# Spreading row norms over the partitions: matmuls with an identity replaced by VectorE block transposes and GpSimd broadcasts

## The diff under test

The matmuls that spread norms are gone. GpSimd writes a pair's norms into the first column of cleared 32-wide blocks, VectorE transposes 32x32 blocks so that the norms of 32 tokens lie along one partition, and GpSimd copies each of the four such partitions over all 128 with `partition_broadcast`. The same is done once for the own rows. In the last pair the last tile of the state update is placed behind the pair's last product. The PSUM ring of the own rows loses the bank of the spread norms.

```diff
@@ TensorE
-        def spread_norms(q):
-            ...
-            for n, c in enumerate(chunks_of(q)):
-                mm = pe.matmul(norm_bank(q)[:, n * P:(n + 1) * P], norm[:, c:c + 1].broadcast_to((P, P)), ident_r[:], start=n == 0,
-                               stop=True, skip_group_check=True)
-            mm.then_inc(norms_spread, 1)
...
             multiply(q, bank_x, A12, k_rows(2))
-            if q + 1 < PAIRS:
-                spread_norms(q + 1)
...
-            add_to_state(last_b, range(1, KT))
+            behind = KT - 1 if q == PAIRS - 1 else KT
+            add_to_state(last_b, range(1, behind))
...
             multiply(q, bank_z, A22, of_t(T4), start=False)
+            if behind < KT:
+                add_to_state(last_b, range(behind, KT))
...
-        for t in range(TT):
-            mm = pe.matmul(bank(("n", 0))[:, t * P:(t + 1) * P], rms_own[:, t:t + 1].broadcast_to((P, P)), ident[:], start=t == 0,
-                           stop=True, skip_group_check=True)
-        mm.then_inc(row_spread, 1)
@@ VectorE
+        def turn_norms(q):
+
+            dve.wait_ge(norm_ready, q)
+            if q > 2:
+                dve.wait_ge(norms_spread, BLOCKS * (q - 2))
+            dve.transpose(norm_rows[:, q % 2].rearrange("p c t -> p (c t)"), norm[:, q % 2].rearrange("p c t -> p (c t)")).then_inc(norms_turned, 1)
+
         def scale_x(q):
 
             wait_x(dve, q)
-            dve.wait_ge(norms_spread, q)
+            dve.wait_ge(norms_spread, BLOCKS * q)
             raw = x_raw[:, q % X_SLOTS]
-            norms = norm_bank(q)[:, 0:2 * P].rearrange("p (c t) -> p c t", c=2).unsqueeze(2).broadcast_to((P, 2, KT, P))
+            norms = norm_spread[:].unsqueeze(2).broadcast_to((P, 2, KT, P))
...
         for q in range(1, PAIRS):
...
                 if SUMMED_IN[m] == q:
                     sum_of_mat(m)
+            if q + 2 < PAIRS:
+                turn_norms(q + 2)
+        dve.wait_ge(rms_own_ready, 1)
+        dve.transpose(rms_own_rows[:].rearrange("p c t -> p (c t)"), rms_own[:].rearrange("p c t -> p (c t)")).then_inc(rms_own_turned, 1)
...
-        dve.tensor_copy(rms_row[:], bank(("n", 0))[:]).then_inc(rms_row_ready, 1)
-        dve.wait_ge(rms_row_ready, 1)
+        dve.wait_ge(rms_row_ready, BLOCKS)
@@ GpSimd
-            pool.tensor_scalar(norm[:, cols], rms[:, cols], NORM_FLOOR, None, ALU.max).then_inc(norm_ready, 1)
+            if q == 1:
+                pool.wait_ge(blocks_cleared, 2)
+            elif q > 2:
+                pool.wait_ge(norms_turned, q - 2)
+            pool.tensor_scalar(norm[:, q % 2, :, 0], rms[:, cols], NORM_FLOOR, None, ALU.max).then_inc(norm_ready, 1)
...
+        def spread_norms(q):
+
+            pool.wait_ge(norms_turned, q)
+            if q > 1:
+                pool.wait_ge(x_scaled, q - 1)
+            for n in range(BLOCKS):
+                tokens = slice(n * BLOCK, (n + 1) * BLOCK)
+                pool.partition_broadcast(norm_spread[:, :, tokens], norm_rows[n * BLOCK:n * BLOCK + 1, q % 2], P).then_inc(norms_spread, 1)
+                pool.wait_ge(norms_spread, BLOCKS * (q - 1) + n + 1)
...
             for n in range(4):
                 pool.tensor_copy(w_t[:, 0, n], t_raw[:, n]).then_inc(thi_ready, 1)
-
-        pool.tensor_copy(ident_r[:], ident[:]).then_inc(ident_ready, 1)
+                if n == 1:
+                    pool.wait_ge(thi_ready, 2)
+                    spread_norms(1)
...
         for q in range(2, PAIRS):
             norms_of(q)
+            pool.wait_ge(rest_ready, q)
+            spread_norms(q)
...
-        pool.tensor_tensor(rms_own[:], ssq_own[:], minus_half[:], ALU.pow).then_inc(rms_own_ready, 1)
+        pool.tensor_tensor(rms_own[:, :, 0], ssq_own[:], minus_half[:], ALU.pow).then_inc(rms_own_ready, 1)
+        pool.wait_ge(rms_own_turned, 1)
+        pool.wait_ge(abs_done, PIECES)
+        for n in range(BLOCKS):
+            pool.partition_broadcast(rms_row[:].rearrange("p (c t) -> p c t", c=TT)[:, :, n * BLOCK:(n + 1) * BLOCK],
+                                     rms_own_rows[n * BLOCK:n * BLOCK + 1], P).then_inc(rms_row_ready, 1)
+            pool.wait_ge(rms_row_ready, n + 1)
```

More of the change, by code:

```diff
@@ L45 @@
 LATE_SLOTS = 2
+BLOCK = 32
+BLOCKS = P // BLOCK
 XO, WQ, WG, WP = 0, 2, 4, 6
@@ L88 @@
 ORDER_COLUMNS = {use: n + 1 for n, use in enumerate(BY_COLUMNS)}
-OWN_RING = [("n", 0)] + OWNED
-ORDER_OWN = {use: n for n, use in enumerate(OWN_RING)}
+ORDER_OWN = {use: n + 1 for n, use in enumerate(OWNED)}
 PRODUCTS = ("P1", "P2", "P6", "P7", "P5", "P3", "P4")
@@ L211, in build @@
     minus_one = sb("minus_one", [P, 2], F32)
-    norm = sb("norm", [P, PREFIX], F32R)
+    norm = sb("norm", [P, 2, 2, BLOCK], F32)
+    norm_rows = sb("norm_rows", [P, 2, 2, BLOCK], F32)
+    norm_spread = sb("norm_spread", [P, 2, P], F32)
     rest = sb("rest", [P, PREFIX], F32)
-    ident_r = sb("ident_r", [P, P], F32R)
     ssq = sb("ssq", [P, PREFIX], F32)
@@ L217, in build @@
     ssq_own = sb("ssq_own", [P, TT], F32)
-    rms_own = sb("rms_own", [P, TT], F32)
+    rms_own = sb("rms_own", [P, TT, BLOCK], F32)
+    rms_own_rows = sb("rms_own_rows", [P, TT, BLOCK], F32)
     asum = sb("asum", [P, PIECES], F32)
@@ L324, in bank_y @@
         return work[1] if q % 2 else work[3]
-    def norm_bank(q):
-        return bank_y(q)
     def slot32(use):
@@ L358, in build @@
     traw_ready, thi_ready, tlo_ready = sem("traw_ready"), sem("thi_ready"), sem("tlo_ready")
-    norm_ready, rest_ready, norms_spread, inverse_ready, ident_ready = (sem(n) for n in ("norm_ready", "rest_ready", "norms_spread", "inverse_ready", "ident_ready"))
+    norm_ready, rest_ready, norms_turned, norms_spread, inverse_ready = (
+        sem(n) for n in ("norm_ready", "rest_ready", "norms_turned", "norms_spread", "inverse_ready"))
     x_scaled, combined = sem("x_scaled"), sem("combined")
@@ L366, in build @@
     whi_ready, wlo_ready, latehi_ready, latelo_ready = (sem(n) for n in ("whi_ready", "wlo_ready", "latehi_ready", "latelo_ready"))
-    ssq_own_ready, ms_own_ready, rms_own_ready, row_spread, rms_row_ready = (
-        sem(n) for n in ("ssq_own_ready", "ms_own_ready", "rms_own_ready", "row_spread", "rms_row_ready"))
+    ssq_own_ready, ms_own_ready, rms_own_ready, rms_own_turned, rms_row_ready, blocks_cleared = (
+        sem(n) for n in ("ssq_own_ready", "ms_own_ready", "rms_own_ready", "rms_own_turned", "rms_row_ready", "blocks_cleared"))
     bank_full, bank_read, bank_scaled, function_done = (sem(n) for n in ("bank_full", "bank_read", "bank_scaled", "function_done"))
@@ L395, in wait_bank_read @@
     def wait_bank_read(engine, use):
-        if use[0] == "n":
-            engine.wait_ge(rms_row_ready, 1)
-        elif scaled(use):
+        if scaled(use):
             engine.wait_ge(bank_scaled, ORDER_COLUMNS[use])
@@ L520, in free_bank @@
             n = ORDER_OWN[use]
-            if n == 0:
-                pe.wait_ge(quarter_silu, quarter(PAIRS - 2, V_A))
-            elif n == 1:
+            if n == 1:
                 pe.wait_ge(quarter_added, added(PAIRS - 1, K_A))
@@ L528, in free_bank @@
                 pe.wait_ge(quarter_added, added(PAIRS - 1, K_B))
+            elif n == 4:
+                pe.wait_ge(quarter_silu, quarter(PAIRS - 2, V_A))
             else:
-                wait_bank_read(pe, OWN_RING[n - 4])
+                wait_bank_read(pe, OWNED[n - 5])
         def early(kind, n, k, parts):
@@ L689, in _ @@
         add_to_state(1)
-        spread_norms(1)
         project("pv", V_, b)
@@ L695, in _ @@
             pair(q)
-        pe.wait_ge(rms_own_ready, 1)
-        free_bank(("n", 0))
-        for t in range(TT):
-            mm = pe.matmul(bank(("n", 0))[:, t * P:(t + 1) * P], rms_own[:, t:t + 1].broadcast_to((P, P)), ident[:], start=t == 0,
-                           stop=True, skip_group_check=True)
-        mm.then_inc(row_spread, 1)
         pe.wait_ge(latelo_ready, WQ)
@@ L946, in function_of @@
                     act.wait_ge(*((rms_own_ready, 1) if kind == "v" else (rms_ready, 1 if n < FIRST else 2)))
-                    norms = rms_own if kind == "v" else rms
-                    act.activation(slot32(use), bank(use)[:], ACT.Silu, scale=norms[:, n:n + 1]).then_inc(bank_read, 1)
+                    norm_of = rms_own[:, n, 0:1] if kind == "v" else rms[:, n:n + 1]
+                    act.activation(slot32(use), bank(use)[:], ACT.Silu, scale=norm_of).then_inc(bank_read, 1)
                     act.wait_ge(bank_read, ORDER_ROWS[use])
@@ L1365, in _ @@
         dve.memset(minus_one[:], -1.0).then_inc(consts_ready, 1)
+        dve.memset(norm[:], 0.0).then_inc(blocks_cleared, 1)
+        dve.memset(rms_own[:], 0.0).then_inc(blocks_cleared, 1)
         for k in range(KT):
@@ L1373, in _ @@
         low_part(PLAIN[1])
+        turn_norms(1)
         for n in range(2):
@@ L1383, in _ @@
         low_t(3)
+        turn_norms(2)
         for q in range(1, PAIRS):
@@ L1416, in _ @@
         low_part(quarters(PAIRS - 1)[K_B])
```

(12 more changed lines are left out.)

## The computation

```python
def rms_norm(x):
    eps = jnp.asarray(jnp.finfo(x.dtype).eps, x.dtype)
    return x * jax.lax.rsqrt(jnp.mean(x * x, axis=-1, keepdims=True) + eps)

xn = rms_norm(x)
q = jax.nn.silu(jnp.einsum('bnd,od->bno', xn, Wq))
k = jax.nn.silu(jnp.einsum('bnd,od->bno', xn, Wk))
v = jax.nn.silu(jnp.einsum('bnd,od->bno', xn, Wv))
g = jax.nn.sigmoid(jnp.einsum('bnd,od->bno', xn, Wg))
o = la_kernel(q, k, v, BS) * g          # causal, kv state = sum of k^T v over earlier tokens
x = _layernorm(x + jnp.einsum('bnd,od->bno', o, Wp), axis=-1)
x = _layernorm(x + _L0_ffn_ref(x, L0_ffn_W_up, L0_ffn_W_gate, L0_ffn_W_down), axis=-1)
```

## The kernel as it stood

| what | value |
|---|---|
| median of 3 runs (lowest to highest) | 391.87 us (391.67 to 391.92) |
| the profiled execution's own time | 392.01 us |
| its span on the slowest core (all cores) | 390.3 us (389.4 to 390.3) |
| TensorE busy | 383.7 us, 98% |
| VectorE / ScalarE / GpSimd busy | 280.4 us, 72% / 235.7 us, 60% / 109.3 us, 28% |
| granted TensorE clock, mean of each core | 0.996 to 1.000 |
| chain that ended last | TensorE 94%, VectorE 2%, all others 4% |
| spreading matmuls of the pairs (L576) | 22, of 222 to 274 ns each in the records |
| spreading matmuls of the own rows (L700) | 8, 0.89 us in the chain |
| GpSimd loads of configuration at the all-reduces | 2 at L1690 and 2 at the L1649 that follows, for each of the two all-reduces; 2 at L1696 |

### Profiler output for the unedited kernel

The page is one execution under the profiler, slowest core; times in us unless marked ns, Lnnn a source line. Parts: engine busy times, 40 slices in busy tenths (PEclk is TensorE's granted clock), DMA queues, the critical chain, the costliest instruction groups (busy, mean ns, idle before and its releaser), DMA issues.

```text
span 390.3 us, 5651 instructions; the slowest of 8 cores (389.4 to 390.3 us)
## 1 busy us (share of the span) xinstructions
PE 383.7 (98%) x2070; PEld 314.2 (81%) x2070; DVE 280.4 (72%) x396; ACT 235.7 (60%) x406; POOL 109.3 (28%) x123
## 2 busy tenths in 40 slices
PE   8999999999999999999999999999999999999994
PEld 7888888888888888888888888888888878878543
DVE  3546994669889877789885768987765776666753
ACT  5579588787778688867667646453310675566300
POOL 1077922304314313054001000000696229200011
PEclk9999999999999999999999999999999999999999
DMA  7999622801756516033172561440000000000011
GB/s 208 293 272 304 218 79 83 246 25 55 217 151 225 163 49 222 2 95 120 55 181 89 169 210 55 147 176 2 0 0 2 2 2 2 2 0 2 2 44 64
DMA packets 12411, 41.25 MB, mean 106 GB/s; under 512 B 1376, under 2 KB 1632, under 8 KB 12256
## 3 DMA queue, kind: packets, MB, share of 16 engines
q1 hardware_dynamic: 12240, 40.83, 33.5%
q10 hardware_dynamic: 144, 0.07, 0.1%
HBM read 39.85 MB, written 1.05 MB: 105 GB/s over the span
## 4 chain that ended last, share of the span: by engine, by line
PE 94%; DVE 2%; issue 1%; DMA 1%; ACT 1%; POOL 0%; POOLq 0%; SPq 0%
PE work L515 46%; PE state L515 24%; PE state L797 9%; PE work L767 4%; PE work L535 3%; PE state L535 3%; PE work L797 2%; PE state L760 1%; DMA raw_vk<-w_vk 1%; PE work L733 1%; DVE stats L1612 1%; DVE y L1609 1%; PE work L576 0%; POOL rstd L1731 0%; DVE y L1624 0%
## 5 line engine op out<-in xcount | busy, mean ns | idle before, releaser
L515 PE MATMUL state<-kv_parts 128*128 128x512 f32 x336 | 83.2, 391 | 0.0
L515 PEld LDWEIGHTS state<-kv_parts 128*128 128x128 f32 x336 | 62.4, 188 | 12.6
L1265 DVE TENSOR_TENSOR kv_parts<-t,kv_parts 128x512 fp32r<-128x512 f32 x56 | 44.3, 796 | 23.6 <-ACT kv_parts L980 17.5
L973 ACT ACTIVATE t<-t,rest 128x512 f32<-128x512 f32 x33 | 23.8, 720 | 22.4 <-DVE t L1324 22.4
L515 PE MATMUL work<-w_t,x_odd 128*128 128x512 f32 x144 | 35.6, 389 | 0.0
L1649 POOL TENSOR_SCALAR ssq<-ssq 128x2 f32<-128x2 f32 (+1 forms) x13 | 5.9, 456 | 101.4 <-ACT rows L998 87.4
L515 PE MATMUL work<-w_kv,x_even 128*128 128x512 f32 x138 | 33.5, 390 | 0.0
L515 PEld LDWEIGHTS work<-w_t,x_odd 128*128 128x128 f32 x144 | 27.0, 188 | 5.6
L515 PEld LDWEIGHTS work<-w_kv,x_even 128*128 128x128 f32 x138 | 25.8, 188 | 5.3
L515 PE MATMUL work<-w_t,x_even 128*128 128x512 f32 x120 | 29.6, 389 | 0.0
L1704 POOL TENSOR_TENSOR s_codes<-codes 128x512 fp8e4<-128x512 fp8e4 x7 | 9.5, 1356 | 68.5 <-DVE sT L1265 57.1
(11 more groups left out here) (198 smaller groups left out, 796.9 us busy)
## 6 DMA issues: line engine op xcount, KB each, us to landing
rows<-x_rows SPq DMA_DIRECT2D x14, 512.0 KB, 7.0
x_raw<-x_pairs SPq DMA_DIRECT2D x12, 512.0 KB, 7.8
stage_r<-w_ffn SPq DMA_DIRECT2D x10, 512.0 KB, 7.9
stage_e<-w_ffn SPq DMA_DIRECT2D x8, 512.0 KB, 6.3
stage_s<-w_ffn SPq DMA_DIRECT2D x8, 512.0 KB, 6.3
late<-w_late SPq DMA_DIRECT2D x6, 512.0 KB, 5.9
stage_c<-w_ffn SPq DMA_DIRECT2D x6, 512.0 KB, 4.6
raw_vk<-w_vk SPq DMA_DIRECT2D x8, 256.0 KB, 6.9
```

Of the source, the lines that this page charges most:

```text
L515: mm = pe.matmul(dst, lhs(a), rhs(b), start=start and n == 0, stop=stop and n == 2, skip_group_check=True)
L973: act.activation(slot32(use), src, ACT.Silu, scale=rest[:, use[1]:use[1] + 1]).then_inc(quarter_silu, 1)
L1265: dve.tensor_tensor(parts_of(use, 1), slot32(use)[:, 0:cols], parts_of(use, 0).bitcast(F32), ALU.subtract).then_inc(lo_ready, 1)
```

## Expected

TensorE bounds the kernel before, and GpSimd was expected to become the bound. 391.9 us plus 55 us of later start for the last pair, less 1 us saved, is about 446 us; predicted 445 us, 424 to 462.

## Measured

New time over old: 1.197, so slower.

| | before | after |
|---|---|---|
| median (runs) | 391.8 us (391.67 to 391.92) | 469.91 us (467.72 to 470.18) |
| ratio, 95% interval | | 1.197 (1.194 to 1.200) |
| span of the profiled execution | 390.3 us | 468.3 us (cores 462.8 to 468.3) |
| TensorE busy | 98% | 86% |
| mean granted TensorE clock | 0.996 to 1.000 | 0.934 to 0.941 |

What follows compares the result with a forecast made beforehand.

Steps and rivals of the forecast that it cites:

- the removed matmuls are worth 3.7 us: On TensorE, 98% busy: dropping the norm-spreading matmuls saves 3.7 us in all, over 11 pairs and the own rows.
- the 0.26 us a pair: On TensorE: each of 11 pairs takes 14.96 us instead of 15.22 us without the matmuls that spread norms.
- the 0.89 us of the own rows: On TensorE: the matmuls removed for the own rows save 0.89 us, still saved behind the last pair's later start.
- partition_broadcast needs the all-reduce's code and every pair pays two switches: On GpSimd: broadcasts need the all-reduce's loaded code and alternate with norms, so each pair pays 5.9 us out, 7.0 us back.
- GpSimd becomes the bound: On GpSimd: the added work needs 19.1 us a pair where TensorE needs 15 us.
- VectorE's fixed order passes its gaps on: On VectorE: scale_x of the next pair blocks it ahead of what the current pair's last product waits for.
- a round is 19.1 us: On GpSimd, each pair: 7.0 us back, about 4 us of norm operations, 5.9 us out, 2.2 us for four broadcasts.
- 5.9 us out: On GpSimd, each pair: the switch of loaded code from norm arithmetic to the broadcasts takes 5.9 us.
- The 4 us of arithmetic: On GpSimd, each pair: five norm operations take about 4 us, 3.8 us in the kernel before, longer beside VectorE.
- the first norms spread near 51.6 us: At the start: second of four casts ends near 43.5 us, first norms are spread near 51.6 us, second pair's at 74 us.
- The shift of the last pair's scaling: On VectorE: the eleventh pair's norms come at 246 us, before scaled at 191.5 us; its start moves by about 55 us.
- The strongest way to the other side: On GpSimd: broadcasts need no switch, a round takes some 6 us, hidden behind TensorE, 388.2 us; faster by over 0.2%: chance 0.04.

## Afterwards

### Why the prediction was right in direction and too small in size

The change moved the spreading of row norms from TensorE matmuls to VectorE transposes and GpSimd partition_broadcasts. The main cause of the 78 us is that on GpSimd the broadcasts and the norm arithmetic (tensor_scalar, tensor_tensor) need different loaded code, so that each pair of chunks pays two switches: out to the broadcasts 8.5 us in the mean, and back 7.2 us. With the arithmetic replaced by copies, which need no switch, and all broadcasts, transposes and waits kept, the kernel took 398.9 us instead of 469.9 us. The forecast had this cause right and the price of one switch too low.

1. That TensorE bounds the kernel before and that the removed matmuls are worth 3.7 us: the size was small beside the rest, and it was forecast too large. In the kernel with copies the pairs started 15.01 us apart in the mean, against 15.21 us before and 14.96 us forecast, so most of the 0.26 us a pair came back; of the 0.89 us of the own rows only about 0.2 us did, since TensorE then waited 0.5 us for another operand. That is some 2.2 us in all.
2. That partition_broadcast needs the all-reduce's code and every pair pays two switches: right. The trace has 22 loads of configuration at the broadcasts and 20 at the norm arithmetic behind them, where the kernel before had 6 at its three all-reduces and 4 at the arithmetic behind two of them. With nothing but one unread broadcast of 0.37 us a pair put into the kernel before, it took 412.6 us instead of 391.9 us. The Trainium skill, "GPSIMD Engine Reference", section "Instruction dispatch", states that the first call to a freshly loaded kernel pays about 6 us with no instruction of its own in the profile. The trace agrees for a switch out with no data in flight (5.8 to 5.9 us) and shows more with data in flight (up to 12.6 us), where the measurement decides.
3. That GpSimd becomes the bound, and that VectorE's fixed order passes its gaps on: right. VectorE waited 77.2 us at scale_x for the broadcasts, and TensorE 51.7 us at the products behind it.
4. That a round is 19.1 us (7.0 back, 4 of arithmetic, 5.9 out, 2.2 of broadcasts): this is the step that failed, in the term "5.9 us out". Measured over ten rounds: 7.24 back, 8.48 out, 1.73 for four broadcasts, 4.0 of arithmetic, and 0.4 for casts and all-reduces in a few of the rounds, 21.87 us in all. The outward switch is 2.6 of the 2.8 us by which a round was too short; the way back was 0.2 us too low and the broadcasts 0.5 us too high. Nine rounds of that, 25 us, less the 1.1 us by which the second pair's norms came early, are the 24 us by which the eleventh pair's were late against the forecast. The 4 us of arithmetic held, though the 3.8 us read for it in the kernel before did not: the five operations there took 4.4 us, from 89.91 to 94.34 us. The forecast took the outward switch from the three all-reduces before, 5.6, 5.8 and 6.1 us, each with about 0.5 MB of loads beside it, and did not ask what would be on the DMA engines at the new places. The change puts a switch into every pair, at the moment when loads are released, up to 2.6 MB at some 200 GB/s. With the reloads cut to a fraction step by step (weight pieces, then rows, then x) the mean outward switch fell from 8.48 over 7.34 and 6.94 to 5.98 us, and the time from 469.9 over 457.3 and 451.4 to 445.9 us. The last kernel, with undisturbed switches, had a round of 19.33 us, where 19.1 us was forecast.
5. The start, with the first norms spread near 51.6 us and the second pair's near 74 us: 51.4 and 72.9 us were measured. The shift of the last pair's scaling, forecast as 55 us, was 78.8 us. Behind it 0.8 us was gained: the span grew by 78.0 us.
6. The strongest way to the other side, that no switch is needed and the time is 388 us, did not come. In the kernel with copies one switch is left, the first, and it alone made that kernel slower than the one before (398.9 us against 391.9): it holds the first pair's scaling back from 45.9 to 50.5 us, and TensorE, idle for 6.8 us, runs its next twelve matmuls at half clock (granted 0.50 to 0.58), which costs 2.5 us more. Without these 9.3 us it would take 389.6 us, an estimate for a change that needed no switch.

The lower clock after the change (0.937 in the mean) is not a cause of its own in the pairs: GpSimd's rounds, which set the pace, do not wait for TensorE (the transposes that they need were done before GpSimd's arithmetic ended in nine of ten rounds), and the last scaling's shift already accounts for the whole difference.

### What to carry to other kernels

Before work moves to GpSimd, look in the trace for MODIFY_POOL_CONFIG and for gaps labelled "issue" around the operations of that kind: broadcasts of 0.37 us each brought 13 to 20 us of switching a pair when they alternated with arithmetic on the same engine. Keep operations that need the same loaded code together, or do the small arithmetic elsewhere; copies ran between broadcasts with no switch. When a latency is taken from a few examples, look at what the DMA engines did in them and at what they will do where the change puts it.

### What the runs showed of the hardware

- In the changed kernel a switch of GpSimd's loaded code out to the broadcasts took 5.8 to 5.9 us with no data moving and up to 12.6 us with 2.6 MB moving beside it; that loads stretch it was shown by taking them away in three steps. With weight pieces small one switch took 6.5 us with no data moving. The way back took 6.9 to 7.5 us in all ten cases of the changed kernel, mostly with the DMA engines idle (share 0.00 to 0.02; 0.19 in two windows, 7.1 and 7.2 us). With one unread broadcast a pair in the kernel before, one way back took 9.8 us, with 110 GB/s moving (1.1 MB).
- Plain copies (tensor_copy) and the all-reduce ran right behind broadcasts with no switch; tensor_scalar and tensor_tensor did not.
- A VectorE block transpose of 128x64 fp32 took 0.24 us and a broadcast of 64 fp32 to 128 partitions 0.36 us, 0.08 us apart: the operations themselves are cheap.
- After 6.8 us of waiting TensorE was granted half its clock (1.2 GHz of 2.4) and twelve matmuls of 128x512 took 5.27 us.
